# Attention block and gated network: PSUM turns and slot order of a software pipeline rearranged

## The diff under test

The order of side work in the steps is changed, and the PSUM banks and turns that go with it:

- Before step 1: the context of the second batch is transposed ahead of the value weight, and its keys are projected there; the transposes of its input and of the output weight go into slot 0 of step 1. In step 1 the values of the first batch, and the context, queries and keys of the third, move to earlier slots; on the DMA queue and GpSimd the second batch's keys go before its queries.
- In every step: the second half of the values moves from slot 1 to slot 2, the transposes of the state from slot 2 to slot 5 (into another bank), those of the first maxima from slot 5 to slot 4; transposes of the input go ahead of those of the outputs in slot 6; on VectorE the statistics of the output all go into slot 7.
- In step 7: the first of the network's products, with the splits that it needs, comes in slot 7 instead of in step 8. The first maxima of batch 6 are stored from the DMA queue of SyncE, not of ScalarE, and the last keys are stacked at the head of the step.

In the diff, cut to its core (ScalarE's copies, not shown here, move to the slots of the work that they follow), the hunks are in this order: PSUM order, SyncE, GpSimd, TensorE, ScalarE's store, VectorE.

```diff
             [("max1", "C", max_t_copied, 2, 2), ("o_b", "D", o_normed, 2, 2), ("o_nt", "D", ot_lo_done, 1, 1),
-             ("max0", "B", max_t_copied, 2, 1), ("o_a", "C", o_normed, 2, 1)],
+             ("x2_t", "E", state_ready, 2, 2), ("o_a", "C", o_normed, 2, 1)],
             [("c_t", "A", ct_lo_done, 1, 1), ("k", "A", k_lo_done, 2, 2), ("x_t", "A", x_t_copied, 1, 1)],
-            [("v", "B", v_done, 1, 1), ("x2_t", "E", state_ready, 2, 2), ("y", "D", x2_done, 1, 1), ("q", "A", q_lo_done, 2, 2)],
+            [("v", "B", v_done, 1, 1), ("max0", "B", max_t_copied, 2, 1), ("y", "D", x2_done, 1, 1), ("q", "A", q_lo_done, 2, 2)],
         ]
...
-        TURNS = {(2, "c_t"): (k_lo_done, 2 * 3), (2, "v"): (q_lo_done, 2 * 3), (2, "max0"): (v_done, 2),
-                 (2, "q"): (max_t_copied, 3), (2, "o_a"): (wo_bv_added, 1), (TAIL, "x2_t"): (uv_done, TP), (TAIL, "y"): (ot_lo_done, B)}
+        TURNS = {(0, "c_t"): (k_lo_done, 1), (0, "x_t"): (q_lo_done, 1), (2, "c_t"): (q_lo_done, 2 * 3), (2, "v"): (k_lo_done, 2 * 3), (2, "k"): (v_done, 2), (2, "max0"): (ct_lo_done, 4),
+                 (2, "q"): (max_t_copied, 3), (2, "o_a"): (wo_bv_added, 1), (LAST, "x2_t"): (x2_done, B - 2),
+                 (LAST, "y"): (state_ready, 2 * (B - 2)), (TAIL, "x2_t"): (uv_done, TP), (TAIL, "y"): (ot_lo_done, B)}
...
                 return pv_bank if n == 0 else misc[0]
-            if use == "max0":
-                return misc[2] if n < 2 else misc[0]
             if use == "x_t":
...
             if use == "v":
-                return misc[1] if n == 0 else misc[2]
+                return misc[1] if n < 2 else misc[2]
+            if use == "c_t":
+                return misc[2] if n == 3 else misc[1]
             if use == "y":
...
             if use == "x2_t":
-                return misc[2] if n < B - 2 else misc[1]
-            return {"o_a": misc[0], "o_b": misc[0], "o_nt": misc[0], "c_t": misc[1], "k": misc[1], "q": misc[2]}[use]
+                return misc[0] if n < B - 3 else misc[2] if n == B - 3 else misc[1]
+            return {"o_a": misc[0], "o_b": misc[0], "o_nt": misc[0], "k": misc[1], "q": misc[2], "max0": misc[2]}[use]
...
         W_ORDER = (1, 0, 2, 3)
-        FIRST_PRODUCTS = (2, 3, 6, 7)
+        FIRST_PRODUCTS = (3, 6, 7)
         SECOND_PRODUCTS = (1, 2, 3, 5)
...
                 n = At(st.base) if 2 <= st.base < B else None
+                if st.base == B - 1:
+                    stack_keys(n, range(C))
                 if c:
...
                     load_context(At(3))
+                    stack_keys(At(1), (0,))
                     stack_queries(At(1), (0,))
-                    stack_keys(At(1), (0,))
                     store_max(b, 0)
+                    stack_keys(At(1), (1,))
                     stack_queries(At(1), (1,))
-                    stack_keys(At(1), (1,))
                     load_x(At(4))
...
                         load_x(At(n.base + 3))
-                    stack_keys(n, range(C))
+                    if st.base < B - 1:
+                        stack_keys(n, range(C))
                     stack_queries(n, range(C))
...
                     normalize_input(At(2))
+                    low_second(1, x_b, k_hi, k_lo, k_lo_done)
                     low_second(0, o_n, q_hi, q_lo, q_lo_done)
-                    low_second(1, x_b, k_hi, k_lo, k_lo_done)
                     pool.wait_ge(max_parts_done, 1)
...
                             project_v(st, b, 0)
-                            project_v(st, b, 1)
                         if a and st.base > 1:
...
                     if j == 2:
+                        if b and st.base > 1:
+                            project_v(st, b, 1)
                         if d:
                             transpose_outputs(st, d, 1)
-                        if e:
+                        if st.base == LAST:
                             transpose_state(st, e)
...
                             project_k(st, a)
+                    if j == 4 and b and st.base > 1:
+                        transpose_max(st, b, 0, "max0")
                     if j == 5:
-                        if b and st.base > 1:
-                            transpose_max(st, b, 0, "max0")
+                        if e and st.base < LAST:
+                            transpose_state(st, e)
                         if d:
...
                     if j == 6:
+                        if a and st.base > 1:
+                            transpose_x(st, a)
                         if c:
                             transpose_outputs(st, c, 0)
-                        if a and st.base > 1:
-                            transpose_x(st, a)
                     if j == 7 and a and st.base > 1:
...
                     if st.base == 1:
+                        if j == 0:
+                            transpose_x(Step(0), At(1))
+                            transpose_weight(3, weight_bank[3])
                         if j == 1:
...
                         if j == 2:
-                            project_k(Step(0), At(1))
+                            project_v(st, b, 0)
+                            project_v(st, b, 1)
                         if j == 3:
...
                         if j == 4:
-                            project_v(st, b, 0)
-                            project_v(st, b, 1)
                             transpose_max(st, b, 0, "max0")
+                            transpose_context(st, a)
                         if j == 5:
-                            transpose_context(st, a)
+                            project_q(st, a)
                         if j == 6:
-                            project_q(st, a)
-                        if j == 7:
                             project_k(st, a)
+                    if st.base == B - 1 and j == 7:
+                        products(0, 0)
                     if st.base == B and j in FIRST_PRODUCTS:
-                        products(0, FIRST_PRODUCTS.index(j))
+                        products(0, 1 + FIRST_PRODUCTS.index(j))
                     if st.base == LAST and j in SECOND_PRODUCTS:
...
                 project_k(Step(-1), At(0), (o,))
+            transpose_context(Step(0), At(1))
             transpose_weight(2, weight_bank[2])
-            transpose_context(Step(0), At(1))
-            transpose_x(Step(0), At(1))
-            transpose_weight(3, weight_bank[3])
+            project_k(Step(0), At(1))
...
                 nc.scalar.copy(max_t[half][:, :], max_bank(at, use)[0:2 * HC * TC, 0:P]).then_inc(max_t_copied, 1)
-                if at.base == B - 2 and half == 0:
-                    act.wait_ge(max_t_copied, at.count(2, 1))
-                    for i in range(2):
-                        act.dma_start(q_st[at.ring][MAX_ROWS[i]:P:GROUP_ROWS, 0:HC // 2, :].bitcast(FP32),
-                                      max_t[0][i * HC * TC:(i + 1) * HC * TC, :].bitcast(FP32)).then_inc(max_stored[0], 16)
...
                                                ALU.mult, ALU.add).then_inc(x2_done, 1)
+
+            def output_statistics(d):
+
                 dve.wait_ge(x2_done, d.count(1, 1))
-                nc.vector.bn_stats(stats2[:, 0, :], x2[:, d.n(), 0, :])
-
-            def output_statistics(d):
-
-                nc.vector.bn_stats(stats2[:, 1, :], x2[:, d.n(), 1, :])
+                for t in range(TC):
+                    nc.vector.bn_stats(stats2[:, t, :], x2[:, d.n(), t, :])
                 dve.drain()
...
                     if st.base == 1:
-                        if j == 0:
-                            split_context(At(1))
                         if j == 5:
+                            split_context(a)
                             input_statistics(At(3))
-                        if j == 6:
-                            split_context(a)
                     if st.base == 2 and j == 0:
...
                         low_q(At(st.base))
-                    if j == 1 and 1 < st.base and st.base + 2 < B:
+                    if j == (3 if st.base == 2 else 1) and 1 < st.base and st.base + 2 < B:
                         input_statistics(At(st.base + 2))
...
                         residual_sum(d)
+                    if st.base == B - 1 and j == 7:
+                        split_lo(0)
                     if j == 7 and d:
...
                         prepare_signs()
-                    if 3 <= st.base <= 6 and j in (1, 3):
-                        split_w1(2 * (st.base - 3) + j // 2)
-                    if st.base == B and j == 0:
-                        split_lo(0)
+                    if 3 <= st.base <= 6 and j == 3:
+                        split_w1(2 * (st.base - 3))
+                        split_w1(2 * (st.base - 3) + 1)
                     if st.base == B and j == 5:
...
             input_statistics(At(1))
-            for o in range(C):
-                low_q(At(0), (o,))
-                low_k(At(0), (o,))
+            low_q(At(0), (0,))
+            low_k(At(0), (0,))
+            split_context(At(1))
```

(51 more changed lines are left out.)

## The program it belongs to

```python
def reference(x, ctx_1024, g_xattn, g_ffn, ...):   # x, ctx: 8 x 256 x 256, f32
    x = x + tanh(g_xattn[0]) * attention(layernorm(x), ctx_1024, ctx_1024)   # 16 heads of 16
    x = x + tanh(g_ffn[0]) * network(layernorm(x))                           # 3 cycles
    return x

def attention(query, key, value):
    q, k, v = (heads(a @ W.T + b) for a, W, b in ((query, Wq, bq), (key, Wk, bk), (value, Wv, bv)))
    p = softmax(q @ k.T / sqrt(16))
    return merge(p @ v) @ Wo.T + bo

def network(x):
    gf = global_net(x.mean(axis=1))          # 256 -> 128 -> 64 -> 1, gelu, sigmoid
    out = x
    for _ in range(3):
        tf = coupling_net(out)               # 256 -> 256 -> 128 -> 64 -> 1, gelu, sigmoid
        out = out + (0.1 + adaptive_range * 2 * (0.7 * gf + 0.3 * tf - 0.5)) * twist(out)
    return out
```

## The kernel as it stood

| | us |
|---|---|
| median of 3 runs | 267.16 (265.54 to 268.98) |
| the profiled execution, its own time | 267.53 |
| its span in the profile | 265.7 |
| TensorE (PE) busy | 240.7 (91%) |
| VectorE (DVE) busy | 192.0 (72%) |
| ScalarE (ACT) busy | 167.5 (63%) |
| GpSimd (POOL) busy | 127.3 (48%) |
| of it VectorE's maxima of the scores, 128 | 81.9 |

### One profiled run, no edit

One profiled execution on the slowest core, in us unless ns is written; L12 is line 12 of the kernel. 1 busy time (PEld: TensorE's weight loads), 2 busy tenths in 40 slices (PEclk: granted clock), 3 DMA queues, 4 the chain that ended last, 5 costly groups with the idle time before them and its releaser, 6 DMA issues.

```text
span 265.7 us, 5749 instructions
## 1 busy us (share of the span) xinstructions
PE 240.7 (91%) x1970; PEld 173.6 (65%) x1970; DVE 192.0 (72%) x478; ACT 167.5 (63%) x362; POOL 127.3 (48%) x194
## 2 busy tenths in 40 slices
PE   6879768999999999999999799999999898999970
PEld 5767556667768777777776576766675666565540
DVE  5589856778898899898888875931411429998876
ACT  2355425566766867867768647778486546656764
POOL 5998940194182182180070160085094699991002
PEclk9999977999999999999999889999999999999996
DMA  6874456115406304304204200000000000000044
GB/s 159 279 235 161 160 140 201 63 33 191 134 1 201 128 0 165 122 4 151 96 4 163 84 2 2 4 2 2 2 1 0 0 2 0 1 0 4 0 155 162
DMA packets 24726, 21.37 MB, mean 80 GB/s; under 512 B 3850, under 2 KB 24666, under 8 KB 24698
## 3 DMA queue, kind: packets, MB, share of 16 engines
q1 hardware_dynamic: 23126, 19.93, 23.0%
q10 hardware_dynamic: 1044, 0.93, 1.1%
q0 software_dynamic: 528, 0.14, 0.4%
HBM read 5.97 MB, written 2.10 MB: 30 GB/s over the span
## 4 chain that ended last, share of the span: by engine, by line
PE 58%; DVE 26%; ACT 4%; DVEq 4%; issue 4%; DMA 1%; ACTq 1%
PE bank L675 19%; PE bank L779 10%; PE bank L710 8%; PE bank L826 8%; DVE neg_max L1404 7%; DVE mixed L1634 4%; PE bank L669 4%; PE bank L718 3%; DVE x L1599 2%; DMA x<-in_L_xattn_Wq_dram 1%; PE bank L855 1%; DVE x L1436 1%; DVE q_lo L1452 1%; DVE uv L1622 1%; PE bank L804 1%
## 5 line engine op out<-in xcount | busy, mean ns | idle before, releaser
L1404 DVE TENSOR_REDUCE neg_max<-bank 128x2 f32<-128x512 f32 x128 | 81.9, 682 | 20.5 <-PE bank L710 20.3
L1200 ACT ACTIVATE probs<-bank 128x512 f32<-128x512 f32 x128 | 69.8, 602 | 10.6 <-PE bank L718 10.2
L710 PE MATMUL bank<-k_st,q_st 63*128 63x256 f32 x256 | 47.5, 311 | 3.1 <-ACT probs L1200 1.7
L718 PE MATMUL bank<-q_st,k_st 64*128 64x256 f32 x256 | 47.6, 313 | 0.0
L710 PEld LDWEIGHTS bank<-k_st,q_st 63*128 63x128 f32 x256 | 33.3, 187 | 20.1 <-issue 10.1
L557 POOL TENSOR_SCALAR xn<-x_in,mean_var,rstd 128x256 f32<-128x256 f32 x14 | 17.1, 1225 | 45.7 <-PE bank L669 45.4
L718 PEld LDWEIGHTS bank<-q_st,k_st 64*128 64x128 f32 x256 | 33.0, 187 | 3.0 <-issue 2.7
L779 PE MATMUL bank<-probs,v_sl 128*32 128x256 f32 x512 | 32.6, 396 | 0.0
L542 POOL TENSOR_TENSOR var_eps<-mean_var_all,eps 128x2 f32<-128x2 f32 x8 | 1.6, 196 | 60.6 <-DVE mean_var_all L1447 60.6
L855 PE MATMUL bank<-v_sl,w_sb 128*128 128x512 f32 x48 | 23.6, 614 | 0.5 <-ACT v_sl L1102 0.5
L779 PEld LDWEIGHTS bank<-probs,v_sl 128*32 128x32 f32 x512 | 15.3, 113 | 11.6 <-issue 1.5
(11 more groups left out here) (203 smaller groups left out, 524.6 us busy)
## 6 DMA issues: line engine op xcount, KB each, us to landing
q_st<-q_hi SPq DMA_DIRECT2D x32, 128.0 KB, 2.1
k_st<-k_hi SPq DMA_DIRECT2D x30, 128.0 KB, 2.1
x_in<-in_x_dram SPq DMA_DIRECT2D x8, 256.0 KB, 3.1
c_in<-in_ctx_dram SPq DMA_DIRECT2D x8, 256.0 KB, 3.1
q_st<-q_lo SPq DMA_DIRECT2D x16, 128.0 KB, 2.1
k_st<-k_lo SPq DMA_DIRECT2D x16, 128.0 KB, 2.1
out_dram<-x SPq DMA_DIRECT2D x4, 256.0 KB, 2.2
out_dram<-x SPq DMA_DIRECT2D x7, 128.0 KB, 1.8
```

The source lines that it names most:

```text
L710: return nc.tensor.matmul(psum[:, t * S:(t + 1) * S], q_st[b.ring][rows, j, t * P:(t + 1) * P], k_st[b.ring][rows, j, :], start=True, stop ...
L718: return nc.tensor.matmul(st_bank[e][:, i * S:(i + 1) * S], k_st[c.ring][rows, 2 * g + i, t * P:(t + 1) * P], q_st[c.ring][rows, 2 * g + i ...
L1200: nc.scalar.activation(probs[:, j, 2 * e_row:2 * e_row + 2, :].rearrange("p i s -> p (i s)"), st_bank[e_row][:, :], ACT.Exp, scale=DK ** - ...
L1404: nc.vector.tensor_reduce(neg_max[:, j // 4, i, j % 4, :], max_psum(b, j, i)[:, :].rearrange("p (t s) -> p t s", t=TC), AX.X, ALU.max, neg ...
```

## Measured

The kernel now needs 1.0% more time.

The changed kernel takes 269.0 us as a median (268.32 to 270.3, 4 runs) against 266.35 us (264.88 to 268.98, 4 runs) for the kernel before: 1.0103 of it, 95% interval [1.0057, 1.0149]. It is slower, and lies above the range of the prediction. A ratio is estimated over the fast runs of both kernels, so it can differ a little from the quotient of the two medians.

A forecast was written before the change was run, and what follows sets the result against it. TensorE was taken as the limit in the middle, busy 19.63 of 20 us, with room where stages start and end. Gains of 0.5 + 0.7 + 0.7 + 1.5 = 3.4 us gave 267.2 - 3.4 = 263.8 us, range 259.0 to 268.5.

The forecast's parts named there:

- the end, counted as zero: Step 7 into 8: 1.4 us of output-network products and two VectorE subtractions move earlier; holes filled, VectorE's path longer, 0 us.
- The strongest way to slower: Products moved ahead wait 2.6 us for VectorE's subtractions and maxima, clock falls longer: 269.5 us; slower had chance 0.07.
- a clock that falls for longer: At the moved products the clock was to fall for longer, and to stay low at the start; part of 269.5 us.
- The start, counted as 2.9 us (0.7 + 0.7 + 1.5): Start: value products ahead of the queries' low part 0.7, second batch's key projection ahead of first scores 0.7, clock 1.5 us.
- that of 1.9 us: TensorE's wait for the queries' low part; half the value products were to go before it, gaining 0.7 us.
- that of 1.7 us: TensorE's wait for the keys' low part before the first scores; the second batch's key projection fills it, gaining 0.7 us.
- the clock was not given back: From 32 to 46 us about 3.4 us was lost to the clock; fewer holes were to return nearly half, 1.5 us.
- VectorE caps the gain in step 1: Step 1: VectorE, busy for most of it, keeps all its reductions and limits the gain; no size given.
- The middle, counted as 0.5 us of gain: Middle steps: evening the slots wins at most 0.37 us of TensorE idle per step; 0.5 us counted over all steps.

## Looking back

### Why the prediction was wrong

The main cause of the slowdown is the output network's first product moved from step 8 into the last slot of step 7, with the splits that it needs. Moved alone in the kernel before, it makes the time 1.0101 of before [1.0063, 1.014], as the whole change does (1.0103 [1.0057, 1.0149]); taken out of the changed kernel, the time is 0.999 of before [0.9946, 1.0034].

**The step that failed: the end, counted as zero.** The prediction saw that the product moves into a step in which VectorE is the limit, that its two subtractions lengthen VectorE's path and that the product fills a hole of TensorE, and set these off against each other. They do not cancel. VectorE works without a pause from the residual sum in slot 6 (147.84 us) to 152.8 us, and TensorE waits for it. Its two subtractions (1.21 us in the chain) now come ahead of the first maxima of step 8, which free the banks for the next scores. And TensorE takes its products in program order: the moved product waits 2.6 us, the length of the last two maxima of step 7 and the two subtractions, and the scores behind it wait too. They could run: with the product put back behind them and only the subtractions left in step 7, they began at 149.3 us. VectorE then waits 0.7 us for these scores. The Trainium skill, page "TensorE: Matmul & The Clock Gate", Part 2, "Step-by-step: what each phase is for", says that matmuls stay in program order while weight loads may be pulled ahead; the trace agrees: no score matmul ran between 148.4 and 152.6 us, when the six of the product were through. The strongest way to slower that the prediction named, this same wait of 2.6 us with a time of 269.5 us, is what happened, wait and time (269.0 us). Its other half, a clock that falls for longer, is not in the trace: from 146 to 166 us the granted clock was 0.91 before and after. The forecast had it as a chance of 7%, and that was for over 2%.

**How the cost divides.** With only the subtractions moved, in two traces at the full clock, the stretch from slot 4 of step 7 to step 9 grew from 29.27 to 30.41 us, 1.14 us: the subtractions alone cost about their own length. The product in front of the scores comes on top. By the times the subtractions are 0.7 of 2.7 us in the kernel before (1.0027 [0.9997, 1.0057] for them alone, 1.0101 for both), and 2.0 of 3.0 us in the changed kernel (1.0066 [1.0035, 1.0096] and 1.0103, each less the 0.999 without both). In runs of one granted clock, 0.970 to 0.972, they are 1.0 of 2.1 us: 267.4 us (4 runs) against 266.5 us (14) for the subtractions alone, 268.5 us (3) against 266.4 us (15) for both, as means, each beside the kernel before on its chip. That is about half, from few runs; the share is not settled. The rest of the 2.7 us goes with a lower clock: over ten runs with the product moved alone the median granted clock was 0.966, against 0.971 in the 31 runs of the kernel before beside them. The kernel before took 267.4 us in its 4 runs at 0.963 to 0.964 and 265.5 us in its 9 runs at 0.976 to 0.978, so that 0.005 is worth some 0.7 us. That the move brought the lower clock about was not tried by itself.

**The start, counted as 2.9 us (0.7 + 0.7 + 1.5): mis-sized.** The new start alone, up to step 2, took 0.9974 of before [0.9944, 1.0005], about 0.7 us less. The waits that were to be filled did go: that of 1.9 us fell to 0.4 us, and that of 1.7 us was gone. But other waits opened: 1.2 us for the second batch's context, needed by the very key projection that was to fill the hole, up to 1.5 us for maxima, 0.7 us for the low part of keys. From 5 to 50 us TensorE's waits for other engines add up to 7.1 us where they were 7.6 us. VectorE kept its work (busy 7.1 of the 8 us from 28 to 36 us, 7.3 us before). And the clock was not given back: from 32 to 46 us it was 0.56 and 0.95 where it had been 0.76 throughout, the same mean, and 0.64 from 30 to 43 us with the new start alone. The prediction said that VectorE caps the gain in step 1 and did not take it off the sum. The profiled execution of the changed kernel flatters the start: its first value products come at 43.53 us, for 45.54 us before, but 0.4 us of that lay ahead of the change, in the first loads (first projection at 8.64 us for 9.08 us), and with the new start alone they came at 44.91 us.

**The middle, counted as 0.5 us of gain: wrong way.** Evened slots make a step 19.70 us where it was 19.45 us; with the new start alone the steps stay at 19.44 us, so it is the new order from step 3 on. Slots 0 to 3 won 0.33 us, slots 4 to 7 lost 0.58 us, and 0.61 us in step 8, whether the product was moved (10.17 us for 9.56 us) or put back (10.17 us); with the product moved alone they took 9.57 us. A step has no single limit: in the second half the chain runs through TensorE, VectorE's residual sum and back to the query products, and four transposes (0.59 us in the chain, as much as the half lost) were put ahead of the output product that the residual waits for. That these transposes are the cause was not tried. Joining the two groups of value products again, with ScalarE's copy left in its new slot, did not help: the steps took 20.0 us.

In sum the prediction had 3.4 us of gain. By the ratios the runs give 0.7 us gained with the new start (0.9974), 0.4 us lost with the new order from step 3 on (0.999 against 0.9974, on two chips and with intervals wider than that), and 3.0 us lost with the product in the changed kernel (1.0103 against 0.999; 2.7 us where it was moved alone): 2.7 us slower in all. Of the 6.1 us between this and the forecast, the end makes 3.0 us, the start 2.2 us and the middle 0.9 us.

### What to carry to other kernels

A hole on one engine is not free to fill when another engine ends it: before work is moved into it, ask which engine the hole waits for, and whether the moved work needs that engine first. An engine that takes its work in order passes such a wait on to all that stands behind it, so a product whose operand comes late belongs behind work that is ready. Work that is moved out of a step where an engine has slack into one where it sets the pace costs about its full length (1.14 us for subtractions of 1.21 us). And a wait that is filled with work that needs the same late engine opens again a little further on: the wait of 1.7 us became one of 1.2 us.

### What the runs showed of the hardware

Executions of one kernel differ with TensorE's granted clock: over 31 runs of the kernel before on one chip it lay between 0.959 and 0.983, and the time between 264.56 and 268.87 us, the longer ones at the lower clock (0.960 at 268.87 us, 0.983 at 264.56 us). It is not all: the 15 runs at 0.970 to 0.972 still lie between 265.69 and 267.55 us. In a window of 2 us the clock is 0.50 or 1.00, apart from windows in which it changes, that is 1.2 or 2.4 GHz. In two traces the same code took 29.27 us at the full clock and 30.58 us where the clock was 0.87 in the 12.1 us of one part. The kernel with the product put back and the values in one piece was profiled in an execution at the full clock from 28 to 240 us, and its first value products began at 41.79 us, with a start that but for the values is the one that in other executions gave 43.4 to 44.9 us. So a profile of one execution can hide or add more than 2 us; before times or stretches of two kernels are compared, the granted clock of each has to be read.

VectorE's subtractions of 128x512 in f32 took 0.68 to 0.69 us each for the four of `q_lo`; in a pair the second begins 0.60 us after the first, so that the pair takes 1.28 us. The Trainium skill, page "VectorE: DVE Perf Modes", in the section on the TRN2 errata, gives 691 ns for an add of this length in f32; the trace agrees for `q_lo`. Of the four of `k_lo` the longest took 0.83 us, for a reason that stays open.
